# Last layer's keys and values projected in the third layer's output stage, their tiles loaded during the expert loop, norm and queries in one stage by block

## The chip, the cores and the metric

The kernel runs on one core of a Trainium2 chip. The core has five engines with a program each: TensorE (PE in the profile; PEld are its weight loads), VectorE (DVE), ScalarE (ACT), GpSimd (POOL) and SyncE (SP), which here issues DMAs and waits for them. They meet only at semaphores. The metric is the device time of one execution in microseconds.

## The reference, cut to what matters

The model is four layers of a gated cross-attention and a feed-forward part. `x` is 2048 tokens by 256 features, the context `ctx` 1601 tokens by 256. Each part is computed from the layer norm of `x` and added with a gate:

```
x = x + tanh(g_xattn[2]) * L2_xattn(layernorm(x), ctx)     # third layer
x = x + tanh(g_ffn[2])   * L2_ffn(layernorm(x))            # top 2 of 8 experts, and one shared
x = x + tanh(g_xattn[3]) * L3_xattn(layernorm(x), ctx)     # last layer
x = x + tanh(g_ffn[3])   * L3_ffn(layernorm(x))
```

The last layer's attention, with 16 heads of 16 features:

```
qh, kh, vh = split_heads(q @ Wq.T), split_heads(ctx @ Wk.T), split_heads(ctx @ Wv.T)
scores = einsum('bhqd,bhkd->bhqk', qh, kh) / sqrt(16)
attn   = softmax(scores, axis=1)                           # over the heads
out    = merge_heads(einsum('bhqk,bhkd->bhqd', attn, vh)) @ Wo.T
```

Its keys and values need the context and two weights, and nothing that an earlier layer computes.

## The kernel before

Activations lie transposed in SBUF (`xT`, `hT`, `ctxT`: 128 partitions, 2 chunks of features, 2048 columns). Tokens go in 4 blocks of 512 (`TB`, `TW`). The program is a row of phases: in one phase every engine runs its own instructions in program order, at its end all engines meet, and then SP clears the semaphores. So a phase lasts as long as its last engine, a DMA that SP waits for included. The order of the instructions is written out by hand; nothing is scheduled by a planner. A float32 product of 128x128 by 128x512 is two matmul rows in the trace.

The phases that the change touches, with their lines before:

- **Output stage** of the third layer (`xattn_l2`, L1814 to L1855). SP issues the loads of `b_o`, of `w_o` (1 MB) and of `attended` (4 DMAs of 2 MB, one a block, out of the scratch `o1024`). PE multiplies `w_o` by each block (64 products, L1835), ACT takes them out (L1845), DVE adds them to `xT` (L1854).
- **Expert loop**, the last phase of `ffn_l2` (L2026 to L2105): a loop over 4 blocks, 14 units in each. SP has no part in it.
- **Norm and projections** of the last layer (`normalise_and_project`, L573, called from `xattn_l3`). PE: means of all four blocks (L615), keys (`K.multiply`, L455), variances (L624), values (`V.multiply`, L534), the spread of 1/std (L631), queries (L455). ACT copies each product of keys or queries twice (L474, L475), DVE cuts it into three bfloat16 parts (`cut`, L490 to L494), SP stores the parts to scratch (L501). DVE copies the values out of PSUM (L552), SP stores them (L561).
- **Load phase** (first phase of `attention_over_heads`, L2133): SP loads the six parts of the keys (L2137, 16 partitions each) and the values (L2138) from scratch and waits for them; DVE writes one small table (L2143).
- **Attention loop** (L2144): 2 passes of 8 tiles of queries. It starts with the load of the first queries (L2183).

In `SplitProjection.multiply` PE waits for a free bank before each product, and the first banks are handed out by ACT, at the head of `take_out`:

```
act.sem_inc(value_ready, BANKS)
for sem in stored:
    act.sem_inc(sem, 16)
```

`BlockNorm` (L142) is the layer norm that the feed-forward parts use: mean, center, square, variance, root, invert, spread, scale, block by block, with buffers for two blocks.

Of the kernel before, what the change touches and what calls it, by code (L numbers as in the profile page):

```python
# [13 lines left out]
BF16 = mybir.dt.bfloat16  # L14
FP16 = mybir.dt.float16
I32 = mybir.dt.int32
ALU = mybir.AluOpType
# [123 lines left out]
class BlockNorm:  # L141
# [3 lines left out]
    MEAN, VAR, SPREAD = 0, 2, 4  # L145

    def __init__(self, nc, held, src, dst, gain=None, shift=None):
# [3 lines left out]
        self.rstd = tile(nc, held, "ln_rstd", [P, 2, P])  # L151

# [7 lines left out]
    def mean(self, pe, C, sems, b):  # L160
        mean_ready, centered, *_ = sems
        if b >= 2:
            pe.wait_ge(centered, b - 1)
        for c in range(DC):
            last = pe.matmul(C.bank(self.MEAN + b % 2), C.mean_w[:, :], self.src[:, c, self.cols(b)],
                             start=c == 0, stop=c == DC - 1)
        last.then_inc(mean_ready, 1)

    def variance(self, pe, C, sems, b):

        _, _, squared, var_ready, std_ready, *_ = sems
        pe.wait_ge(squared, b + 1)
        if b >= 2:
            pe.wait_ge(std_ready, b - 1)
        for c in range(DC):
            for j in range(TW // P):
                last = pe.matmul(C.ps[32 * j:32 * j + 32, self.VAR + b % 2, 0:P], C.mean_w[:, 0:32],
                                 self.sq[:, b % 2, c, j * P:(j + 1) * P], start=c == 0, stop=c == DC - 1)
        last.then_inc(var_ready, 1)

    def spread_out(self, pe, C, sems, b):
        rstd_ready, spread, scaled = sems[5:8]
        pe.wait_ge(rstd_ready, b + 1)
        if b >= 2:
            pe.wait_ge(scaled, b - 1)
        for j in range(TW // P):
            last = pe.matmul(C.ps[:, self.SPREAD + b % 2, j * P:(j + 1) * P], C.pick_block[:, j, :], self.rstd[:, b % 2, :],
                             start=j == 0, stop=j == TW // P - 1, skip_group_check=True)
        last.then_inc(spread, 1)

    def center(self, dve, C, sems, b):
        mean_ready, centered, *_ = sems
        dve.wait_ge(mean_ready, b + 1)
        dve.tensor_tensor(self.dst[:, :, self.cols(b)], self.src[:, :, self.cols(b)],
                          self.both(C.bank(self.MEAN + b % 2)), ALU.subtract).then_inc(centered, 1)
# [8 lines left out]
    def scale(self, dve, C, sems, b):  # L204
        centered, squared, spread, scaled = sems[1], sems[2], sems[6], sems[7]
        x = self.dst[:, :, self.cols(b)]
        dve.wait_ge(centered, b + 1)
        dve.wait_ge(squared, b + 1)
        dve.wait_ge(spread, b + 1)
        dve.tensor_tensor(x, x, self.both(C.bank(self.SPREAD + b % 2)), ALU.mult).then_inc(scaled, 1)  # L210
# [8 lines left out]
    def root(self, act, C, sems, b):  # L219
        var_ready, std_ready, rstd_ready = sems[3:6]  # L220
        act.wait_ge(var_ready, b + 1)
        if b >= 2:
            act.wait_ge(rstd_ready, b - 1)
        act.activation(self.std[:, b % 2, :], C.ps[:, self.VAR + b % 2, 0:P], ACT.Sqrt, bias=C.eps[:, :]).then_inc(std_ready, 1)
# [192 lines left out]
class SplitProjection:  # L417
# [85 lines left out]

    def all_stored(self, sp, sems):
        for sem in sems[4:]:
            sp.wait_ge(sem, 16 + 16 * self.passes * (self.tiles_a_pass // self.SLOTS))
# [61 lines left out]
def normalise_and_project(nc, C, src, split, q, k, v, gain=None, shift=None, loads=()):  # L568
# [5 lines left out]
    with ExitStack() as held:  # L574
# [11 lines left out]
        with phase(nc, *names) as (block, weights_in, mean_ready, centered, squared, var_ready, std_ready, rstd_ready,  # L586
# [59 lines left out]
            def _(dve):  # L646
# [20 lines left out]
                Q.cut(dve, q_sems)  # L667

# [647 lines left out]
def features(dram):  # L1316

    return dram.rearrange("(c p) t -> p c t", p=P)
# [470 lines left out]
def xattn_l2(nc, C, A, W):  # L1789
# [20 lines left out]
    with ExitStack() as held:  # L1810
        aT = tile(nc, held, "attended", [P, ic, T])
        w_o = tile(nc, held, "w_o", [P, ic, D])
        b_o = tile(nc, held, "b_o", [P, DC])

        with phase(nc, "w_in", "in0", "in1", "in2", "in3", "product_ready", "biased") as (
                block, w_in, in0, in1, in2, in3, product_ready, biased):
            block_in = (in0, in1, in2, in3)

            @block.sync
# [20 lines left out]
            def _(act):  # L1840
                act.wait_ge(w_in, 32)
# [7 lines left out]
            def _(dve):  # L1849
                for b in range(TB):  # L1850
# [64 lines left out]
def ffn_l2(nc, C, A, W):  # L1915
# [13 lines left out]
    with ExitStack() as held:  # L1929
# [96 lines left out]
        with phase(nc, "h_psum", "silu_ready", "hid_step", "out_psum", "out_done", "spread_psum") as (  # L2026
                block, h_psum, silu_ready, hid_step, out_psum, out_done, spread_psum):
# [82 lines left out]
def attention_over_heads(nc, C, q_scr, k_scr, v_scr, out):  # L2110
# [12 lines left out]
    with ExitStack() as held:  # L2123
        k_st = tile(nc, held, "k_heads", [P, heads, S], BF16)
        q_st = tile(nc, held, "q_heads", [P, 2, heads, QW], BF16)
        v_st = tile(nc, held, "v_heads", [P, KT, heads, 32])
# [200 lines left out]
def xattn_l3(nc, C, A, W):  # L2327
    heads, dh = 16, 16
    with ExitStack() as held:
        w = tile(nc, held, "w_qkv", [P, 3, DC, D])  # L2330
        normalise_and_project(
            nc, C, C.xT, SPLIT3, (w[:, 0], dh ** -0.5, None, W["q256"]), (w[:, 1], 1.0, None, W["k256"]),
            (w[:, 2], heads, dh, 32, None, W["v0"]),
            loads=[(w[:, n], features(A["L3_xattn_" + k])) for n, k in enumerate(("Wq", "Wk", "Wv"))])
    attention_over_heads(nc, C, W["q256"], W["k256"], W["v0"], C.hT)
    with ExitStack() as held:
# [5 lines left out]
                   op0=ALU.mult, op1=ALU.add))  # L2342

# [75 lines left out]
STAGES = [xattn_l0, ffn_l0, xattn_l1, ffn_l1, xattn_l2, ffn_l2, xattn_l3, ffn_l3]  # L2419
# [29 lines left out]
```

## Time and profile before

| what | value |
|---|---|
| time, median of 3 runs | 5466.66 us (5465.03 to 5467.91) |
| profiled execution | 5462.57 us |
| its span, first to last instruction | 5460.9 us |
| granted TensorE clock, mean over the span | 0.881 |

The profiled execution is one of its own: it lies 4.09 us (0.07%) under the median of the other runs. Its span leaves 1.67 us outside the first and last instruction. The granted clock is given as a share of 2.4 GHz; a stretch at 0.50 ran at the lower level, 1.2 GHz, and one between is a mix of the two.

### The profile page before, as it was taken

What the parts mean: (1) busy time and instruction counts of PE and PEld (TensorE: products, weight loads), DVE (VectorE), ACT (ScalarE), POOL (GpSimd) and SP (SyncE); (2) the same over time, 40 slices, a digit from 0 to 9 for tenths busy, and PEclk for the clock granted to TensorE, in tenths of its full rate; (3) what the DMA queues carried; (4) which work ended last, traced back from release to release, by engine and by line L of the source; (5) the groups of instructions that cost most, each with busy time, mean ns of one, the idle gap of its engine ahead of it and who ended that gap; (6) DMA issues with size and microseconds to landing.
All of it is one profiled execution on the core that took longest, in us unless ns stands there. A gap on an engine that the chain in (4) does not pass through costs nothing. (4 is left out here: it accounts for less than half of the span.)

```text
span 5460.9 us, 70878 instructions
## 1 busy us (share of the span) xinstructions
PE 4413.0 (81%) x26306; PEld 1856.5 (34%) x26306; DVE 3641.1 (67%) x5210; ACT 2201.0 (40%) x3346; POOL 1736.2 (32%) x1087
## 2 busy tenths in 40 slices
PE   5897996637899888788999899978984777677775
PEld 2232332313222336432222222234432444344443
DVE  6886887564777121347777677722245999899995
ACT  1676775202466412433555455511122333233331
POOL 0000000010000000004666566610004888688882
PEclk7898998868899889898999999998996877787777
DMA  4111010002100003242020202030024000000000
GB/s 126 27 29 25 17 28 24 0 0 67 33 16 10 20 5 108 94 148 59 20 51 20 51 20 51 20 116 0 0 82 66 7 8 9 9 8 6 9 6 21
DMA packets 198910, 193.57 MB, mean 35 GB/s; under 512 B 66603, under 2 KB 170475, under 8 KB 197944
## 3 DMA queue, kind: packets, MB, share of 16 engines
q1 hardware_dynamic: 198584, 189.25, 13.3%
q8 instruction: 201, 3.29, 0.3%
q14 instruction: 125, 1.02, 0.1%
HBM read 122.71 MB, written 59.89 MB: 33 GB/s over the span
## 5 line engine op out<-in xcount | busy, mean ns | idle before, releaser
L1219 ACT ACTIVATE a2e_st<-ps,fp_cols 128x512 f32<-128x512 f32 (+1 forms) x832 | 534.1, 685 | 466.1 <-PE ps L1086 465.6
L2267 ACT ACTIVATE e_heads<-ps 128x1024 f32<-128x1024 f32 (+1 forms) x416 | 403.0, 1020 | 778.7 <-PE ps L2223 778.7
L898 DVE TENSOR_REDUCE a2mx_part<-ps 128x1 f32<-128x512 f32 x1088 | 587.2, 569 | 186.3 <-PE ps L880 185.4
L1015 POOL TENSOR_TENSOR a2acc<-a2acc,a2e_st 128x1536 f32<-128x1536 f32 (+1 forms) x176 | 619.9, 3522 | 262.9 <-ACT a2e_st L1219 260.6
L2320 POOL TENSOR_TENSOR sum_a<-e_heads 128x1024 f32<-128x1024 f32 (+1 forms) x208 | 489.2, 2352 | 617.9 <-ACT e_heads L2267 617.1
L2324 POOL TENSOR_TENSOR sum_a<-sum_a 128x512 f32<-128x512 f32 (+5 forms) x624 | 509.9, 817 | 48.9
L2212 PE MATMUL ps<-q_heads,k_heads 96*128 96x128 bf16 (+1 forms) x3328 | 313.1, 253 | 252.1 <-ACT e_heads L2267 165.3
L1086 PE MATMUL ps<-a2q_st,a2k_st 128*128 128x512 f16 (+3 forms) x1664 | 484.0, 383 | 14.3 <-issue 9.4
L898 DVE TENSOR_REDUCE a0mx_part<-ps 128x1 f32<-128x512 f32 (+1 forms) x816 | 424.6, 565 | 100.1 <-PE ps L880 96.8
L2303 DVE TENSOR_TENSOR e_heads<-e_heads,ps 128x2048 f32<-128x2048 f32 (+1 forms) x208 | 475.6, 2287 | 7.2
L1111 PE MATMUL ps<-a2e_st,a2v_st 128*64 128x512 f32 (+1 forms) x1664 | 448.8, 618 | 0.0
L880 PE MATMUL ps<-a0k_st,a0q_st 102*128 102x512 bf16 x1088 | 354.9, 353 | 76.4 <-DMA a0q_st<-no_maxima 42.8
L2223 PE MATMUL ps<-max_top,neg_identb 128*128 128x512 bf16 (+1 forms) x832 | 296.5, 493 | 141.8 <-DVE max_top L2293 94.7
L880 PE MATMUL ps<-a2k_st,a2q_st 128*128 128x512 f16 x1088 | 373.0, 350 | 31.7 <-DMA a2q_st<-scr_q 27.0
L2282 DVE TENSOR_REDUCE max_top<-ps 128x128 bf16<-128x2048 f32 (+1 forms) x138 | 316.0, 2290 | 102.1 <-PE ps L2212 99.8
L2212 PEld LDWEIGHTS ps<-q_heads,k_heads 96*128 96x128 bf16 (+1 forms) x3328 | 237.4, 115 | 415.4 <-ACT e_heads L2267 313.4
L898 DVE TENSOR_REDUCE a1mx_part<-ps 128x1 f32<-128x512 f32 (+1 forms) x512 | 268.7, 570 | 95.9 <-PE ps L880 90.8
L1086 PE MATMUL ps<-a0q_st,a0k_st 99*128 99x512 bf16 (+1 forms) x832 | 306.6, 389 | 24.7 <-issue 14.4
L410 POOL PARTITION_ALL_REDUCE fp_all<-fp_max x12 | 4.1, 389 | 1002.3 <-DVE fp_max L386 1002.3
L1219 ACT ACTIVATE a1e_st<-ps,fp_cols 128x512 f32<-128x512 f32 (+1 forms) x416 | 261.1, 686 | 129.7 <-PE ps L1086 128.8
L2235 PE MATMUL ps<-e_heads,v_heads 128*32 128x128 f32 x6656 | 295.0, 333 | 8.3 <-DVE e_heads L2303 8.3
L1221 ACT ACTIVATE a0e_st<-ps,pad_col 128x512 f32<-128x512 f32 x384 | 240.8, 687 | 99.7 <-PE ps L1086 98.8
(367 smaller groups left out, 6621.3 us busy)
## 6 DMA issues: line engine op xcount, KB each, us to landing
w<-in_L_ffn_w SPq DMA_DIRECT2D x16, 1024.0 KB, 7.4
a2q_st<-scr_q SPq DMA_DIRECT2D x54, 256.0 KB, 4.8
a2k_st<-scr_k SPq DMA_DIRECT2D x15, 800.5 KB, 11.2
a2v_st<-scr_v SPq DMA_DIRECT2D x5, 1664.0 KB, 19.0
scr_k<-k_part SPq DMA_DIRECT2D x32, 256.0 KB, 2.4
scr_q<-q_part SPq DMA_DIRECT2D x32, 256.0 KB, 2.4
scr_o<-a2on SPq DMA_DIRECT2D x32, 256.0 KB, 2.1
attended<-scr_o SPq DMA_DIRECT2D x4, 2048.0 KB, 17.2
```

What stands on the lines that cost most here:

```text
L880: pe.matmul(C.ps[:, SMAX + count % SMAX_N, 0:chunk_cols(c)], q_st[0:max_rows, s % Q_SLOTS, 0, j, d * P:(d + 1) * P], k_st[0:max_rows, s // ...
L898: last = dve.tensor_reduce(to, src, AX.X, ALU.max)
L1015: eng.tensor_tensor(a, first, e_st[0:kw, t % E_SLOTS, heads_, :], ALU.add).then_inc(mine, 1)
L1086: last = pe.matmul(to, k_st[0:r, s // TB, ch, j, ks], q_st[0:r, s % Q_SLOTS, ch, j, :], start=ch == 0, stop=ch == m_chunk)
L1111: last = pe.matmul(C.ps[64 * (j % 2):64 * (j % 2) + 64, PV + n, :], v[:, j, :], e[:, j, :], **flags)
L1219: last = act.activation(to, src, ACT.Exp, scale=exp_scale[0:kw, :])
L2212: last = pe.matmul(to[:, i, :], k_st[0:R, h, kt * P:kt * P + kw], q_st[0:R, n % 2, h, :], start=i % HG == 0, stop=True, skip_group_check=True)
L2267: act.activation(e_st[0:kw, u % E_SLOTS, HP * half:HP * half + HP, :], half_unit(u, half), ACT.Exp).then_inc(exp_done, 1)
L2282: dve.tensor_reduce(m, all_heads(u), AX.XY, ALU.max).then_inc(max_done, 1)
L2303: dve.tensor_tensor(e, e, r, ALU.mult).then_inc(p_done, 1)
L2320: pool.tensor_tensor(a, e[:, 0:8, :], e[:, 8:16, :], ALU.add).then_inc(sum_step, 1)
L2324: pool.tensor_tensor(a[:, 0:n, :], a[:, 0:n, :], a[:, n:2 * n, :], ALU.add).then_inc(sum_step, 1)
```

## The change

The keys and values of the last layer move ahead of the third layer's output products: `K` and `V` are built in the output stage, SP loads their weights first, PE multiplies keys, then values, then `w_o`. The four loads of `attended` move from SP's queue to ACT's, at the head of ACT's program. The tiles `k_heads` and `v_heads` live in a new class `HeadTiles`; SP fills them in the expert loop's phase. The norm of the last layer is a `BlockNorm` in banks 4 to 7, and the queries of a block are multiplied, taken out, cut and stored behind the norm of that block, in banks 0 to 3 (`normalise_and_query`, new). Its buffers for variance and spread are one bank each (`narrow`). The load phase keeps DVE's small table only.

```
+        w_kv = tile(nc, held, "w_kv_last", [P, 2, DC, D])
+        K = SplitProjection(nc, held, "k", C.ctxT, w_kv[:, 0], SPLIT3, 1.0, None, W["k256"])
+        V = ValueProjection(nc, held, w_kv[:, 1], 16, 16, 32, None, W["v0"])
...
             @block.sync
             def _(sp):
+                for n, k in enumerate(("Wk", "Wv")):
+                    sp.dma_start(w_kv[:, n], features(A["L3_xattn_" + k])).then_inc(kv_w_in, 16)
...
                 sp.dma_start(w_o[:, :, :], features(A["L2_xattn_Wo"])).then_inc(w_in, 16)
-                for b in range(TB):
-                    t = slice(b * TW, (b + 1) * TW)
-                    sp.dma_start(aT[:, :, t], features(W["o1024"])[:, :, t]).then_inc(block_in[b], 16)
+                K.store(sp, k_sems)
+                V.store(sp, v_sems)
+                K.all_stored(sp, k_sems)
+                V.all_stored(sp, v_sems)
 
             @block.tensor
             def _(pe):
+                pe.wait_ge(kv_w_in, 32)
+                K.multiply(pe, C, k_sems)
+                pe.wait_ge(k_sems[1], K.all_out)
+                V.multiply(pe, C, v_sems)
+                pe.wait_ge(v_sems[1], KT * V.halves)
                 pe.wait_ge(w_in, 32)
...
             @block.scalar
             def _(act):
+                for b in range(TB):
+                    t = slice(b * TW, (b + 1) * TW)
+                    act.dma_start(aT[:, :, t], features(W["o1024"])[:, :, t]).then_inc(block_in[b], 16)
+                K.take_out(act, C, k_sems)
                 act.wait_ge(w_in, 32)
...
             @block.vector
             def _(dve):
+                K.cut(dve, k_sems)
+                V.take_out(dve, C, v_sems)
...
+            @block.sync
+            def _(sp):
+                heads_kv.load(sp, W, kv_in)
+
             def first_used(b, u):
...
+            @block.tensor
+            def _(pe):
+                N.mean(pe, C, n_sems, 0)
+                N.mean(pe, C, n_sems, 1)
+                for b in range(TB):
+                    N.variance(pe, C, n_sems, b)
+                    if b + 2 < TB:
+                        N.mean(pe, C, n_sems, b + 2)
+                    N.spread_out(pe, C, n_sems, b)
+                    if b == 0:
+                        pe.wait_ge(weights_in, 16 * len(loads))
+                    if b:
+                        pe.wait_ge(scaled, b)
+                        Q.multiply_block(pe, C, q_sems, b - 1)
+                pe.wait_ge(scaled, TB)
+                Q.multiply_block(pe, C, q_sems, TB - 1)
...
+                for b in range(TB):
+                    N.invert(dve, n_sems, b)
+                    if b + 2 < TB:
+                        N.center(dve, C, n_sems, b + 2)
+                    N.scale(dve, C, n_sems, b)
+                    if b:
+                        Q.cut_block(dve, q_sems, b - 1)
+                Q.cut_block(dve, q_sems, TB - 1)
...
+                for b in range(TB):
+                    N.root(act, C, n_sems, b)
+                    if b + 2 < TB:
+                        N.square(act, n_sems, b + 2)
+                    if b:
+                        Q.take_out_block(act, C, q_sems, b - 1)
+                Q.take_out_block(act, C, q_sems, TB - 1)
...
-        with phase(nc, "kv_in") as (block, kv_in):
-            @block.sync
-            def _(sp):
-                for n, (_, part) in enumerate(PRODUCTS):
-                    sp.dma_start(k_st[n * dh:(n + 1) * dh], k_scr[part, :, 0:S].rearrange("(h d) t -> d h t", d=dh)).then_inc(kv_in, 16)
-                sp.dma_start(v_st[:, :, :, :], v_scr).then_inc(kv_in, 16)
-                sp.wait_ge(kv_in, 16 * (len(PRODUCTS) + 1))
-
+        with phase(nc) as (block,):
```

ACT's program in the output stage, before (L1845 takes out the products of `w_o`; L985 is the end of the loop ahead of it, L67 the end of the phase):

```order
L985 COMPARE_AND_BRANCH
L1839 UNCONDITIONAL_BRANCH
L1845 ACTIVATE hT<-ps,b_o 128x512 x8
L67 UNCONDITIONAL_BRANCH
L271 UNCONDITIONAL_BRANCH
```

The same place in the changed kernel (L1978 are the loads of `attended`, L480 and L481 the two copies of a product of the keys, in a loop):

```order
L1106 COMPARE_AND_BRANCH
L1974 UNCONDITIONAL_BRANCH
L1978 DMA attended<-scr_o 128x8x512 x4
L471 UNCONDITIONAL_BRANCH
L471 ISA
L475 ISA
L480 ACTIVATE k_part<-ps 128x512
L481 ACTIVATE k_val<-ps 128x512
```

Four DMA issues now stand on ACT ahead of everything else in this phase, and the loop that takes out the keys stands between them and the take-out of `w_o`.

DVE's program in the norm and projections of the last layer, before, from the end of the keys' loop on (L541 and L552 fill the values, L660 scales the norm, L490 to L494 cut the queries):

```order
L480 COMPARE_AND_BRANCH
L654 RECIPROCAL ln_rstd<-ln_std 128x512
L541 MEMSET values 128x2048
L552 COPY values<-ps 128x16x16 x13
L660 TENSOR_TENSOR hT<-hT,ps 128x512 x8
L480 UNCONDITIONAL_BRANCH
L480 ISA
L486 REGISTER_ALU
L490 TENSOR_TENSOR q_rest<-q_val,q_part 128x512
```

In the changed kernel, from the scale of block 0 on (L208 inverts, L200 centers, L216 scales; L545 to L549 cut the queries of a block):

```order
L216 TENSOR_TENSOR hT<-hT,ps 128x2x512
L208 RECIPROCAL ln_rstd<-ln_std 128x128
L200 TENSOR_TENSOR hT<-xT,ps 128x2x512
L216 TENSOR_TENSOR hT<-hT,ps 128x2x512
L545 TENSOR_TENSOR q_rest<-q_val,q_part 128x512
L547 CAST q_part<-q_rest 128x512
L549 TENSOR_TENSOR q_part<-q_rest,q_part 128x512
L545 TENSOR_TENSOR q_rest<-q_val,q_part 128x512
L547 CAST q_part<-q_rest 128x512
L549 TENSOR_TENSOR q_part<-q_rest,q_part 128x512
L208 RECIPROCAL ln_rstd<-ln_std 128x128
L216 TENSOR_TENSOR hT<-hT,ps 128x2x512
```

The values are gone from this place, and the inversion of block 2 (the second L208 row) stands behind the cut of block 0's queries; block 3's stands in the same way behind the cut of block 1's.

SP's program at the load of the heads' tiles, before (L70 to L73 clear the semaphores of the phase ahead):

```order
L73 ISA x33
L69 UNCONDITIONAL_BRANCH
L2134 UNCONDITIONAL_BRANCH
L2137 DMA k_heads<-scr_k 16x16x1601 x6
L2138 DMA v_heads<-scr_v 128x6656
L67 UNCONDITIONAL_BRANCH
L70 UNCONDITIONAL_BRANCH
L73 ISA
```

In the changed kernel (L2183 is SP's part of the expert loop's phase, L743 and L555 its part of the norm and queries):

```order
L2183 UNCONDITIONAL_BRANCH
L2065 DMA k_heads<-scr_k 16x16x1601 x6
L2066 DMA v_heads<-scr_v 128x6656
L67 UNCONDITIONAL_BRANCH
L70 UNCONDITIONAL_BRANCH
L73 ISA x7
L69 UNCONDITIONAL_BRANCH
L740 UNCONDITIONAL_BRANCH
L743 DMA w_q<-in_L_xattn_Wq 128x2x256
L555 DMA scr_q<-q_part 128x3x512 x8
```

The load stands one phase earlier, and nothing stands ahead of it in its phase.

## Rows read from the trace of the kernel before

**Rows 1.** Windows by stage: PE, PEld, DVE, ACT, POOL busy, granted clock, DMA share, GB/s.
```profile
3590.57:3661.28 70.71, 56.58 (x129) 24.84 (x129) 6.01 (x8) 5.50 (x8) 0.00 (x0) 0.90 0.37 134
3715.85:4018.36 302.51, 302.36 (x720) 132.59 (x720) 75.73 (x110) 38.58 (x60) 0.00 (x0) 0.99 0.00 0
4020.65:4090.25 69.60, 55.21 (x156) 28.49 (x156) 48.00 (x79) 23.57 (x38) 0.00 (x0) 0.92 0.42 151
4090.25:4145.51 55.26, 0.00 (x0) 0.00 (x0) 0.20 (x1) 0.20 (x1) 0.00 (x0) 0.50 0.99 151
```

**Rows 2.** SP's waits around the load phase: total us, times, longest.
```profile
SPq L67 <- DMA v_heads<-scr_v: 48.8, 1, 48.8
```

**Rows 3.** SP's DMA issues in time: start, us, count.
```profile
3591.53 12.44 SPq L1826 DMA_DIRECT2D attended<-scr_o  x4
...
4093.40 2.28 SPq L2138 DMA_DIRECT2D v_heads<-scr_v  x1
4145.51 5.79 SPq L2183 DMA_DIRECT2D q_heads<-scr_q  x12
```

**Rows 4.** Line L1826: issue ns (min/median/max), starts; then issue to landing.
```profile
L1826 SPq DMA_DIRECT2D attended<-scr_o x4: 582/3220/5295, 3591.5 to 3598.7; - x4
...
DMA to landing us min/median/max: 10.6/17.2/19.7
```

**Rows 5.** PE in the output stage, in time: start, us, idle before.
```profile
3602.28 56.57 PE L1835 MATMUL ps<-attended,w_o 128*128 128x512 f32 x128 [17.38 <-DMA attended<-scr_o]
```

**Rows 6.** PE in the norm and projections, in time.
```profile
4020.65 8.80 PE L615 MATMUL ps<-xT,mean_w 128*128 128x512 f32 x16 [2.44 <-PEq L69]
4030.97 13.99 PE L455 MATMUL ps<-ctxT,w_qkv 128*128 x32 [1.52 <-ACTq L462]
...
4054.53 9.72 PE L534 MATMUL ps<-w_qkv,ctxT 128*128 128x256 f32 x36 [4.04 <-DVE values L552]
```

**Rows 7.** DVE in the norm and projections, in time.
```profile
4047.92 0.69 DVE L494 TENSOR_TENSOR k_part<-k_rest,k_part 128x512 bf16<-128x512 f32 x1
...
4052.25 1.76 DVE L541 MEMSET values<- 128x2048 f32 x1 [0.38 <-issue]
...
4064.36 0.42 DVE L552 COPY values<-ps 128x256 f32<-128x256 f32 x1 [0.44 <-PE ps L534]
...
4084.35 0.69 DVE L494 TENSOR_TENSOR q_part<-q_rest,q_part 128x512 bf16<-128x512 f32 x1
```

**Rows 8.** Groups of 4030.9 to 4090: busy us, mean ns, idle before.
```profile
L490 DVE TENSOR_TENSOR q_rest<-q_val,q_part 128x512 f32<-128x512 f32 x8 | 5.5, 686 | 0.6 <-ACT q_val L475 0.6
...
L474 ACT ACTIVATE q_part<-ps 128x512 bf16<-128x512 f32 x8 | 4.8, 597 | 25.8 <-PE ps L455 25.8
L475 ACT ACTIVATE q_val<-ps 128x512 f32<-128x512 f32 x8 | 4.7, 591 | 0.0
...
L492 DVE CAST q_part<-q_rest 128x512 bf16<-128x512 f32 x8 | 3.4, 426 | 0.3
```

**Rows 9.** A block norm in the third layer (3661 to 3682), in time.
```profile
3669.01 0.95 DVE L202 RECIPROCAL ln_rstd<-ln_std 128x128 f32<-128x128 f32 x1 [2.80 <-ACT ln_std L224]
3676.70 1.16 DVE L210 TENSOR_TENSOR hT<-hT,ps 128x1024 f32<-128x1024 f32 x1
...
3676.84 1.16 PE L187 MATMUL ps<-ln_rstd,pick_block 128*128 128x128 f32 x8 [0.60 <-DVE ln_rstd L202]
```

**Rows 10.** Windows of 2 us, columns as in rows 1.
```profile
4022.00:4024.00 2.00, 2.00 (x3) 0.67 (x2) 0.42 (x1) 0.00 (x0) 0.00 (x0) 0.50 0.98 321
...
4056.00:4058.00 2.00, 2.00 (x6) 1.56 (x6) 0.85 (x2) 0.00 (x0) 0.00 (x0) 0.50 1.01 380
...
3606.00:3608.00 2.00, 2.00 (x6) 0.85 (x5) 0.00 (x0) 0.00 (x0) 0.00 (x0) 1.00 1.05 387
...
3620.00:3622.00 2.00, 2.00 (x6) 0.95 (x5) 0.00 (x0) 0.00 (x0) 0.00 (x0) 1.00 0.00 0
```

**Rows 11.** DMA issues of the whole run: count, KB each, median us to landing.
```profile
w_qkv<-in_L_xattn_Wk SPq DMA_DIRECT2D x2, 256.0 KB, 3.0
```

More of the change, by code:

```diff
@@ L502, in store, with block_tiles, multiply_block @@
                              self.part[:, n % self.SLOTS, :, :]).then_inc(stored[n % self.SLOTS], 16)
+    def block_tiles(self, b):
+        return [(b * self.outs + m, m) for m in range(self.outs)]
+    def multiply_block(self, pe, C, sems, b):
+        product_ready, value_ready, *_ = sems
+        for n, m in self.block_tiles(b):
+            if n >= BANKS:
+                pe.wait_ge(value_ready, n - BANKS + 1)
+            for k in range(DC):
+                last = pe.matmul(C.bank(n % BANKS), self.w[:, k, m * P:(m + 1) * P], self.src[:, k, b * TW:(b + 1) * TW],
+                                 start=k == 0, stop=k == DC - 1)
+            last.then_inc(product_ready, 1)
@@ new lines, in take_out_block @@
+    def take_out_block(self, act, C, sems, b):
+        product_ready, value_ready, top_ready, _, *stored = sems
+        for n, m in self.block_tiles(b):
+            slot = n % self.SLOTS
+            act.wait_ge(product_ready, n + 1)
+            if n >= self.SLOTS:
+                act.wait_ge(stored[slot], 16 * (n // self.SLOTS))
+            args = {"func": ACT.Copy, "scale": self.scale}
+            act.activation(self.part[:, slot, 0, :], C.bank(n % BANKS), **args).then_inc(top_ready, 1)
+            act.activation(self.val[:, slot, :], C.bank(n % BANKS), **args).then_inc(value_ready, 1)
@@ new lines, in cut_block @@
+    def cut_block(self, dve, sems, b):
+        _, value_ready, top_ready, split_step, *_ = sems
+        for n, m in self.block_tiles(b):
+            slot = n % self.SLOTS
+            v, p, left = self.val[:, slot, :], self.part[:, slot], self.rest[:, n % 2, :]
+            done = n * self.steps
+            dve.wait_ge(top_ready, n + 1)
+            dve.wait_ge(value_ready, n + 1)
+            dve.tensor_tensor(left, v, p[:, 0, :], ALU.subtract).then_inc(split_step, 1)
+            dve.wait_ge(split_step, done + 1)
+            dve.tensor_copy(p[:, 1, :], left).then_inc(split_step, 1)
+            dve.wait_ge(split_step, done + 2)
+            dve.tensor_tensor(p[:, 2, :], left, p[:, 1, :], ALU.subtract).then_inc(split_step, 1)
@@ new lines, in store_block, with blocks_stored @@
+    def store_block(self, sp, sems, b):
+        split_step, stored = sems[3], sems[4:]
+        for n, m in self.block_tiles(b):
+            sp.wait_ge(split_step, (n + 1) * self.steps)
+            sp.dma_start(self.scratch[:, m * P:(m + 1) * P, b * TW:(b + 1) * TW].rearrange("n p t -> p n t"),
+                         self.part[:, n % self.SLOTS, :, :]).then_inc(stored[n % self.SLOTS], 16)
+    def blocks_stored(self, sp, sems):
+        for slot in range(self.SLOTS):
+            sp.wait_ge(sems[4 + slot], 16 * len(range(slot, TB * self.outs, self.SLOTS)))
@@ L1912, in _, with __init__, load, ffn_l2 @@
                 dve.tensor_tensor(gates, score[:, :, :], wide(best[:, :, :]), ALU.mult)
-def ffn_l2(nc, C, A, W):
+class HeadTiles:
+    def __init__(self, nc, held):
+        self.k = tile(nc, held, "k_heads", [P, 16, S], BF16)
+        self.v = tile(nc, held, "v_heads", [P, KT, 16, 32])
+    def load(self, sp, W, kv_in):
+        for n, (_, part) in enumerate(SPLIT3.products):
+            sp.dma_start(self.k[16 * n:16 * n + 16], W["k256"][part, :, 0:S].rearrange("(h d) t -> d h t", d=16)).then_inc(kv_in, 16)
+        sp.dma_start(self.v[:, :, :, :], W["v0"]).then_inc(kv_in, 16)
+        sp.wait_ge(kv_in, 16 * (len(SPLIT3.products) + 1))
+def ffn_l2(nc, C, A, W, heads_kv):
     experts, ff = 8, 192
@@ L2123, in attention_over_heads @@
     with ExitStack() as held:
-        k_st = tile(nc, held, "k_heads", [P, heads, S], BF16)
+        k_st, v_st = heads_kv.k, heads_kv.v
         q_st = tile(nc, held, "q_heads", [P, 2, heads, QW], BF16)
-        v_st = tile(nc, held, "v_heads", [P, KT, heads, 32])
         neg_ident = tile(nc, held, "neg_identb", [P, P], BF16)
@@ L2324, in _, with xattn_l3, out_l3 @@
                         pool.tensor_tensor(a[:, 0:n, :], a[:, 0:n, :], a[:, n:2 * n, :], ALU.add).then_inc(sum_step, 1)
-def xattn_l3(nc, C, A, W):
-    heads, dh = 16, 16
+def xattn_l3(nc, C, A, W, heads_kv):
     with ExitStack() as held:
[L2330 to L2335, printed above, removed]
+        w = tile(nc, held, "w_q", [P, DC, D])
+        normalise_and_query(nc, C, C.xT, SPLIT3, (w, 16 ** -0.5, None, W["q256"]), [(w[:, :, :], features(A["L3_xattn_Wq"]))])
+    attention_over_heads(nc, C, W["q256"], heads_kv, C.hT)
+def out_l3(nc, C, A):
     with ExitStack() as held:
@@ L2342, in xattn_l3, with ffn_l2_and_xattn_l3 @@
                    op0=ALU.mult, op1=ALU.add))
+def ffn_l2_and_xattn_l3(nc, C, A, W):
+    with ExitStack() as held:
+        heads_kv = HeadTiles(nc, held)
+        ffn_l2(nc, C, A, W, heads_kv)
+        xattn_l3(nc, C, A, W, heads_kv)
+    out_l3(nc, C, A)
 def ffn_l3(nc, C, A, W):
```

67 lines of the change are left out of this document (49 added, 18 removed).

## The prediction

> **What bounds the kernel now.** I read the windows by stage first [rows 1]. Four stretches carry the change: 70.71 us of output stage, 302.51 of expert loop, 69.60 of norm and projections, 55.26 of load. In the load phase no engine does more than 0.20 us of work, while the DMA engines are busy for a share of 0.99. SP's waits say for what: 48.8 us for `v_heads` [rows 2]; the last issue ends at 4095.68, so the load has landed at 4144.5, and the next phase begins 1.0 us later [rows 3]. In the expert loop PE is busy for 302.36 of 302.51 us and the DMA engines do nothing. So 55 us of pure transfer stand beside 302 us in which the DMA engines are free.
>
> The output stage is PE's: 128 matmuls in 56.57 us behind a wait of 17.38 us for `attended` [rows 5]. The norm and projections are a chain through PE, ACT and DVE; PE is busy for 55.21 of 69.60 us, DVE for 48.00 [rows 1].
>
> **The load, moved.** It starts with the expert loop's phase, where SP has nothing ahead of it, and needs about 54 us of 302. If that cover were gone, the rest of it would stand at the loop's end. Does it slow the loop? Beside transfers at 387 GB/s PE started 6 matmuls in 2 us, and 6 without any [rows 10]. I price this at nothing. What is left of the load phase is DVE's 0.20 us and the change of phases, 1.0 us as above: 1.3 us. Gain: 55.3 - 1.3 = **54.0 us** (bounds 52 to 54).
>
> **The output stage, longer.** All offsets are from the phase's start, 3590.57.
> - *Start of the keys.* PE's first product waits for banks that ACT hands out behind its four DMA issues. The trace shows no issue on ACT. On SP the four took 12.44 us, singly 0.58 to 5.30 [rows 4]: the issue is held until earlier transfers have moved, and 5.4 us is what 2 MB need at 387 GB/s [rows 10]. SP ended them 13.4 us into the phase, behind `w_o` (1 MB). On ACT `w_o` is not ahead in the queue but moves at the same time, with 0.5 MB of new weights. Bounds: 4 x 0.58 = 2.3 us if ACT is never held, some 14 if it gets its share behind SP's 1.6 MB. I take SP's 13.4 and start the keys at 13.5.
> - *Keys.* 32 matmuls took 13.99 us [rows 6]. They now follow an idle stretch. The 128 matmuls of `w_o` did so too: 59.0 us from their start to the next phase's first matmul (3661.28, the stretch's end), 2.4 of it behind the last of them. At the 0.43 us apiece of the keys, 55.0, the whole would have been 57.3, so the cold start costs some 1.7. End: 13.5 + 14.0 + 1.7 = 29.2.
> - *Cut and values.* Before, the keys' products ended at 4044.96 and DVE's last cut at 4048.61, 3.6 us later [rows 6, 7]. Then the inversion stood there, which is gone; the memset takes 0.38 + 1.76, and from its end to the last copy it was 4064.78 - 4054.01 = 10.8 [rows 7]. End: 29.2 + 3.6 + 2.1 + 10.8 = 45.7. Stores lie beside this; each tile has four slots.
> - *Then `w_o`.* `attended` has long landed (some 26 us for its 8.4 MB and the weights at 387 GB/s), so the 17.38 us of wait are gone. 45.7 + 0.2 + 57.3 = 103.2 to the next phase's first matmul, against 70.7 before. Loss: **32.5 us**; by the bounds for ACT 23 to 36, the upper with 3 us for stores that share the DMA engines with `attended`.
>
> **Norm and queries by block.** Offsets from PE's first matmul. A block norm of the third layer shows the lead-in [rows 9]: its first inversion ended at 3669.96, 8.7 us after its first matmul at 3661.28. Then by the code: spread 0 (1.16), scale 0 (1.16), inversion 1 (0.95), spread 1 (1.16), and the queries of block 0 start at 13.2. Variance 1, mean 3 and center 3 lie beside these.
>
> A block's queries are 8 matmuls, a quarter of 13.99: 3.5 us, end 16.7. Its last tile then needs two copies on ACT (1.1) and a cut on DVE (0.69 + 0.43 + 0.69), 3.0 with handovers [rows 8]. And here stands a wait that is new: DVE's inversion of block 2 stands behind the cut of block 0, PE's spread behind that inversion, and the queries of block 1 behind that spread. So the cut ends at 19.7, inversion 20.7, spread 21.9; queries 1 end at 25.4, cut 28.4, spread 3 at 30.6. Queries 2 and 3 run back to back: 37.6, last cut 40.6. PE stands idle twice for about 3.4 us.
>
> To this comes the clock. After 2.44 us of idle time at the head of this stage the granted clock fell to 0.50 for a while [rows 10], and the 16 matmuls took 8.80 us [rows 6] instead of 6.9: 1.9 us. After 4.04 us of waiting for DVE it fell again at 4056 [rows 6, 10]. I add 0.9 for the head, half of that loss, since part of it lies beside the first center, and 1.9 for each of the two gaps: 45.3. From DVE's last cut to the next phase it was 4090.25 - 4085.04 = 5.2 [rows 7], the last store and its landing. Stage: 50.5 us instead of 69.60. Gain: **19.1 us**; without the clock's part 23, and with all four blocks of queries at 1.2 GHz (14 instead of 3.8) 9.
>
> **Sum.** -54.0 + 32.5 - 19.1 = -40.6 us. The profiled execution of 5462.57 would be 5422.0. The median of the runs lies 4.1 us above it, and from 5466.66 it is **5426.1 us**. The bounds of the terms, each with the others as taken: 23 to 36 for the output stage give 5416.6 to 5429.6, the query stage 5422 to 5436; all good ends together -54 + 23 - 23, 5413; all bad ends -52 + 36 - 9, 5442.
>
> A page speaks on the first of the terms. In "DMA: Bandwidth & Descriptors" of the Trainium skill, the section "Issuing engines are not separate DMA queues" says that issuing from several engines only saves the sequencer's time to initiate, "which is usually small relative to the DMA itself". By that ACT would be free at once and the sum would be near rival A. The row of 12.44 us on SP is not small, and where the page and the row differ I follow the row.
>
> **Rivals.**
> - *A. ACT is not held.* The keys start when their weights have landed: 3.0 us after an issue [rows 11], with two more issues about 4. That is 9.5 earlier than taken, and the stage's end moves with it: 5416.6. For it: ACT's queue is empty, and the first issue took 0.58 on SP. Against: the median of the four was already 3.22 [rows 4], and only `w_o`'s 1 MB stood ahead of them.
> - *B. The query stage runs at 1.2 GHz after its first gap.* PE waits for DVE and ACT as long as it multiplies there. All four blocks at the lower level: 10.2 more, 5436. For it: both gaps of 2.4 and 4.0 us were followed by 0.50 [rows 10]. Against: the first of them cost 1.9 us in all, so the clock came back within the 16 matmuls. [...]
> - *C. Slower: the output products run at the lower clock.* `w_o` now follows a stage of small products that wait for DVE. If its 128 matmuls ran at 0.86 us instead of 0.43, that is +55 us, and the time would be 5481. It decides from 95 of the 128 matmuls on (40.6 / 0.43). Against: behind the wait for `attended` the clock was at 1.00 by 3606 [rows 10], and nothing in these matmuls is new.
> - *D. It does not do what it says.* The load could lie in the loop and be paid there: the loop would have to become 41 us longer, 13%, and the time about 5467. Against: [rows 10], and 302 us for 54.
>
> **How the numbers follow.** The forecast as worked out (within 6 us) has 0.60, A 0.14, B 0.14, C 0.05, D 0.03; 0.04 remain for gains above all bounds. A measurement of this kernel tells about 0.2%, 11 us, from no change. The forecast, A and B are all faster by 30 us or more: with the rest 0.91. Same: 0.04, D and parts of C. Slower: 0.05. The range reaches over A, B and the good and bad ends of the bounds: 5410 to 5445.
>
> **What would show it.** In the profile after: no phase of 48.8 us with SP waiting for `v_heads`; from the last cut to the first load of `q_heads` 6 to 7 us instead of 60. The expert loop 302 to 303 us with DMA in its first sixth. In the output stage four DMA issues on ACT of together 10 to 14 us, the first matmul of the keys right behind them, the first of `w_o` near 46 us and without a wait for a DMA. In the query stage two idle times of PE of 3 to 4 us before L193 with DVE's inversion as their end, and a length of 48 to 53 us. I am wrong if ACT's issues are short, if the clock stays low, or if the loop pays for the load.

## The result, and the profile after

The changed kernel took 5429.98 us (median of 4 runs, 5425.98 to 5431.06) and the kernel before, timed beside it, 5465.84: a ratio of 0.9933 [0.9918, 0.9947], some 36 us faster. The profiled execution took 5429.43 us with a span of 5427.7, 33.2 less than before; the mean clock was 0.886.

The windows by stage (us, then PE, PEld, DVE, ACT, POOL busy, granted clock, DMA share, GB/s) answer to [rows 1]; the loop's is cut to its first 302 us:

```profile
3591.59:3699.99 108.40, 85.85 (x212) 42.15 (x212) 27.05 (x46) 14.06 (x24) 0.00 (x0) 0.89 0.43 153
3755.43:4057.90 302.47, 301.21 (x708) 132.42 (x720) 76.14 (x111) 38.57 (x60) 0.00 (x0) 0.99 0.18 28
4059.77:4111.47 51.70, 34.55 (x144) 17.79 (x144) 27.20 (x37) 15.45 (x25) 0.00 (x0) 0.83 0.19 66
4111.47:4112.53 1.06, 0.00 (x0) 0.00 (x0) 0.19 (x1) 0.21 (x1) 0.00 (x0) 0.50 0.00 0
```

The load phase fell from 55.26 to 1.06 us. The loop now carries the transfers (a DMA share of 0.18 where there was 0.00); from its first matmul to the next stage's it is 4059.77 - 3755.43 = 304.3 us, before 4020.65 - 3715.85 = 304.8. Norm and queries take 51.70 where they took 69.60 with keys and values among them. The output stage, to the next phase's first matmul, takes 3700.03 - 3591.59 = 108.4 instead of 70.7.

SP's waits answer to [rows 2]: the wait for `v_heads` is as long as before, but it lies in the loop's phase.

```profile
SPq L67 <- DMA v_heads<-scr_v: 49.3, 1, 49.3
```

SP's issues answer to [rows 3]: the heads are loaded from 3754.89 on, and the first load of queries follows 1.06 us behind the query stage.

```profile
3754.89 3.08 SPq L2065 DMA_DIRECT2D k_heads<-scr_k  x6
3758.01 2.26 SPq L2066 DMA_DIRECT2D v_heads<-scr_v  x1
...
4112.53 5.80 SPq L2334 DMA_DIRECT2D q_heads<-scr_q  x12
```

The output stage, PE in time, then ACT, then DVE (start, us, what it does, idle before and its end). They answer to [rows 5, 6] and show the chain that the prediction sums:

```profile
3606.82 17.03 PE L461 MATMUL ps<-ctxT,w_kv_last 128*128 x32 [20.90 <-ACTq L468]
3626.20 5.41 PE L592 MATMUL ps<-w_kv_last,ctxT 128*128 128x256 f32 x16 [2.35 <-ACT k_val L481]
3632.30 8.21 PE L592 MATMUL ps<-w_kv_last,ctxT 128*128 128x256 f32 x36 [0.69 <-DVE values L610]
3641.52 55.20 PE L1970 MATMUL ps<-attended,w_o 128*128 128x512 f32 x128 [1.01 <-DVE values L610]
3700.03 3.24 PE L171 MATMUL ps<-xT,mean_w 128*128 128x512 f32 x7 [3.31 <-PEq L69]
```

```profile
3591.56 15.09 ACTq L1978 DMA_DIRECT2D attended<-scr_o  x4
...
3621.28 0.60 ACT L480 ACTIVATE k_part<-ps 128x512 bf16<-128x512 f32 x1 [3.16 <-DMA scr_k<-k_part]
...
3623.02 0.60 ACT L480 ACTIVATE k_part<-ps 128x512 bf16<-128x512 f32 x1 [0.66 <-DMA scr_k<-k_part]
```

```profile
3628.95 0.69 DVE L500 TENSOR_TENSOR k_part<-k_rest,k_part 128x512 bf16<-128x512 f32 x1
3630.02 1.76 DVE L599 MEMSET values<- 128x2048 f32 x1 [0.38 <-PE ps L592]
...
3637.17 0.42 DVE L610 COPY values<-ps 128x256 f32<-128x256 f32 x1 [1.50 <-DMA scr_v<-values]
...
3641.04 0.42 DVE L610 COPY values<-ps 128x256 f32<-128x256 f32 x1 [0.24 <-DMA scr_v<-values]
```

ACT issued for 15.09 us, PE waited for ACT's queue (L468 hands out the banks) until 15.2 us into the phase, and two copies of ACT waited 3.8 us for stores of the keys. The output products start 49.9 us into the phase, and behind the values, not behind a DMA.

The four issues of ACT by themselves (ns, min/median/max; us to landing), to set beside [rows 4]:

```profile
L1978 ACTq DMA_DIRECT2D attended<-scr_o x4: 511/2796/8890, 3591.6 to 3597.8; - x4
...
DMA to landing us min/median/max: 10.5/20.6/24.6
```

PE in the norm and queries, with three idle times that DVE's inversion ends, and DVE's inversion of block 2 right behind the cut:

```profile
4070.21 1.98 PE L193 MATMUL ps<-ln_rstd,pick_block 128*128 128x128 f32 x8 [2.05 <-DVE ln_rstd L208]
...
4076.13 3.60 PE L520 MATMUL ps<-hT,w_q 128*128 128x512 f32 x8
...
4083.83 1.95 PE L193 MATMUL ps<-ln_rstd,pick_block 128*128 128x128 f32 x8 [3.52 <-DVE ln_rstd L208]
4085.57 4.52 PE L520 MATMUL ps<-hT,w_q 128*128 128x512 f32 x8
...
4094.18 2.05 PE L193 MATMUL ps<-ln_rstd,pick_block 128*128 128x128 f32 x8 [3.52 <-DVE ln_rstd L208]
4096.02 7.84 PE L520 MATMUL ps<-hT,w_q 128*128 128x512 f32 x16
```

```profile
4082.22 0.69 DVE L549 TENSOR_TENSOR q_part<-q_rest,q_part 128x512 bf16<-128x512 f32 x1
4082.83 0.95 DVE L208 RECIPROCAL ln_rstd<-ln_std 128x128 f32<-128x128 f32 x1
```

The spread behind each idle time took 1.95 to 2.05 us, against 1.16 in [rows 9], and the queries of block 1 took 4.52 where those of block 0 took 3.60. Windows of 2 us show the granted clock of these places (columns as above):

```profile
4070.00:4072.00 2.00, 1.79 (x8) 1.68 (x8) 1.23 (x2) 0.74 (x1) 0.00 (x0) 0.59 0.00 0
4084.00:4086.00 2.00, 2.00 (x9) 1.91 (x10) 0.09 (x1) 0.00 (x0) 0.00 (x0) 0.50 0.50 173
4086.00:4088.00 2.00, 2.00 (x4) 0.79 (x3) 1.13 (x1) 0.00 (x0) 0.00 (x0) 0.65 0.00 0
...
4098.00:4100.00 2.00, 2.00 (x6) 0.92 (x5) 0.06 (x1) 1.08 (x2) 0.00 (x0) 1.00 0.00 0
```

### The profile page after: what moved, and what is told of

It is laid out like the page before. It is cut to its first block and busy times, and to the rows that moved or that the text cites. A ratio compares the mean times of both kernels' runs of the same rounds, so it can differ in the third digit from the quotient of the medians.

```text
span 5427.7 us, 70923 instructions
## 1 busy us (share of the span) xinstructions
PE 4416.8 (81%) x26366; PEld 1862.8 (34%) x26378; DVE 3640.4 (67%) x5205; ACT 2201.7 (41%) x3349; POOL 1735.9 (32%) x1087
## 5 line engine op out<-in xcount | busy, mean ns | idle before, releaser
L2433 DVE TENSOR_REDUCE max_top<-ps 128x128 bf16<-128x2048 f32 (+1 forms) x138 | 315.9, 2289 | 47.8 <-PE ps L2363 45.4
```

The lines of the kernel that those rows point to most:

```text
L2433: dve.tensor_reduce(m, all_heads(u), AX.XY, ALU.max).then_inc(max_done, 1)
```

## The experiments

The theory was the sum of the prediction. Its rivals stand at three points: whether the load is free in the loop, whether ACT's hold sets the length of the output stage, and whether waits for DVE and the clock set that of the query stage. Offsets in the output stage are from SP's first issue in it.

**The load in a phase of its own again.** Undoes this one part; everything else stays.

```
-            @block.sync
-            def _(sp):
-                heads_kv.load(sp, W, kv_in)
-
             def first_used(b, u):
...
-        with phase(nc) as (block,):
+        with phase(nc, "kv_in") as (block, kv_in):
+            @block.sync
+            def _(sp):
+                heads_kv.load(sp, W, kv_in)
```

> The changed kernel, with the load of k_heads and v_heads back in its own phase ahead of the attention loop; all else stays. If the load is free in the expert loop (theory): the phase of 1.06 us becomes 55 us, the expert loop keeps its 304.3 us up to the next phase's first matmul, and the time is 54 us above the changed kernel, near 5484 and thus 18 us above the kernel before. If the loop pays part of it (rival): the expert loop gets shorter by that part, and the time is less than 54 us above.

Measured: 5483.29 us, ratio 1.0035 [1.0022, 1.0048]. The window of the phase (columns as above):

```profile
4110.58:4165.43 54.85, 0.00 (x0) 0.00 (x0) 0.20 (x1) 0.21 (x1) 0.00 (x0) 0.50 0.99 152
```

The loop without the load took 304.87 us from first matmul to first matmul, with it 304.34. So the load costs the loop nothing, and without this part the change is a loss: what the output stage pays is more than the query stage gains.

**The load four times over.** SP loads the same tiles four times in the loop's phase.

```
-        for n, (_, part) in enumerate(SPLIT3.products):
...
+        for turn in range(4):
+            for n, (_, part) in enumerate(SPLIT3.products):
...
+            sp.wait_ge(kv_in, 16 * (len(SPLIT3.products) + 1) * (turn + 1))
```

> The changed kernel, with k_heads and v_heads loaded four times over in the expert loop, each time waited for. Theory (the loop's 304 us are free for DMA): SP waits for some 4 x 52 = 208 us, and the loop keeps its 304.3 us up to the next phase's first matmul. Rival (transfers slow the loop a little): it grows by four times what one load costs; 4 us or more would be seen.

Measured, one run: 5426.66 us. The window of the loop:

```profile
3760.00:4056.00 296.00, 295.36 (x701) 130.06 (x712) 75.66 (x110) 38.56 (x60) 0.00 (x0) 1.00 0.73 111
```

With the DMA engines busy for 0.73 of the loop PE is still busy for 295.36 of 296.00 us, and from first matmul to first matmul the loop takes 304.2 us, as with one load (304.3). The loop would hide four times what it hides now.

**Two loads of `attended` behind the keys.** Two of the four stay at ACT's head, two follow its take-out of the keys.

```
-                for b in range(TB):
+                def load_block(b):
...
+                for b in range(2):
+                    load_block(b)
                 K.take_out(act, C, k_sems)
+                for b in range(2, TB):
+                    load_block(b)
```

> The changed kernel, with ACT issuing two loads of attended at the head of the output stage and two behind the take-out of the keys. Theory (ACT's issues hold the banks and so the keys): the first matmul of the keys comes some 4 to 5 us into the phase instead of 15.2, and the stage of 108.4 us is 10 to 12 shorter, the time near 5419. Rival (the keys would be held anyway, by their weights or by stores that share the DMA engines): the start moves, but the end of the values by under 4 us.

**All four behind the keys.** The same edit with `range(0)` and `range(0, TB)`.

> The changed kernel, with all four loads of attended issued behind the take-out of the keys. Theory: keys start at 4 to 5 us as in the run with two loads late, and since no load of attended shares the DMA engines, ACT's wait for a store of the keys (3.8 us in all in the changed kernel) falls to some 1 us as in the kernel before; the output products may then wait up to 3 us for the first block; stage 10 to 13 us shorter, time near 5418. Rival (the store wait has nothing to do with attended): ACT's wait for the stores stays at 3 us or more.

Measured: 5429.38 us, ratio 0.9938 [0.9924, 0.9951], and 5429.16 us, ratio 0.9936 [0.9921, 0.9951]. Neither can be told from the changed kernel; the stages take 107.2 and 107.9 us. The hold was real. Two loads by themselves keep ACT for 1.14 us, where the third and the fourth of four took 5.00 and 8.89:

```profile
3589.82 1.14 ACTq L1978 DMA_DIRECT2D attended<-scr_o  x2
```

The keys now start 8.1 and 3.8 us into the phase instead of 15.2, and what they wait for is their weights. ACT's waits for stores of the keys fell from 3.8 us to 1.7 and to none, so the loads of `attended` ahead of them were the cause. But the products of `w_o` start 48.7 and 46.8 us into the phase, not much before the 49.9 of the changed kernel. DVE's waits with all loads late, and PE in time, show why:

```profile
DVE values L610 <- DMA scr_v<-values: 14.8, 8, 7.9
```

```profile
3593.84 15.95 PE L461 MATMUL ps<-ctxT,w_kv_last 128*128 x32 [9.44 <-DMA w_kv_last<-in_L_xattn_Wv]
...
3625.19 5.35 PE L592 MATMUL ps<-w_kv_last,ctxT 128*128 128x256 f32 x16 [5.56 <-DVE values L610]
...
3636.88 57.81 PE L1970 MATMUL ps<-attended,w_o 128*128 128x512 f32 x128 [4.74 <-DVE values L610]
```

The tile of the values has four slots. DVE may write a slot again only when its store has landed, and the stores (256 KB each) now move beside the 8 MB of `attended`: they landed after 5.5 us in the median instead of 2.3, and DVE's waits for them grew from 4.2 to 14.8 us. Behind its wait of 4.74 us PE also ran at a granted clock of 0.50 up to 3642, so the products of `w_o` took 57.81 us instead of 55.20. My theory of a gain of about 10 us by the hold alone fell; a new one took its place: the transfer of `attended` overlaps with stores wherever it is put here, and the tile that is stored in few slots beside it waits.

**All four late, and thirteen slots for the values.** The tile gets one slot for each of the 13 stores; its ones are written once, at the head of DVE's program, where DVE waits anyway.

```
+class AllValues(ValueProjection):
+
+    SLOTS = KT
+
+    def ones(self, dve, sems):
+        dve.memset(self.out[:, :, :, :], 1.0).then_inc(sems[2], 1)
+        dve.wait_ge(sems[2], 1)
...
             @block.vector
             def _(dve):
+                V.ones(dve, v_sems)
                 K.cut(dve, k_sems)
```

> All four loads of attended behind the take-out of the keys, and the values with 13 slots instead of 4, so that DVE never waits for a store; DVE writes the ones at the head of its program instead of between the cut and the copies. Theory (what kept the stage long in the two runs with late loads was DVE's wait for the stores of the values, 11 to 15 us, beside the transfer of attended): the values end some 33 us into the phase instead of 50, and the stage is 15 to 17 us shorter than 108.4, the time near 5414. Rival (the output products then wait for attended itself): the stage gets shorter by under 8 us, with a wait for a DMA ahead of the first output product.

Measured: 5412.27 us, ratio 0.9902 [0.9885, 0.9919]. PE in time, and the DMA issues of the stage (count, KB each, median us to landing):

```profile
3596.74 15.93 PE L461 MATMUL ps<-ctxT,w_kv_last 128*128 x32 [9.56 <-DMA w_kv_last<-in_L_xattn_Wv]
3613.84 11.49 PE L592 MATMUL ps<-w_kv_last,ctxT 128*128 128x256 f32 x52 [1.18 <-ACT k_val L481]
3625.85 55.20 PE L1987 MATMUL ps<-attended,w_o 128*128 128x512 f32 x128 [0.52 <-DVE values L640]
```

```profile
attended<-scr_o ACTq DMA_DIRECT2D x4, 2048.0 KB, 24.2
scr_v<-values SPq DMA_DIRECT2D x13, 256.0 KB, 15.2
```

In the changed kernel the stores of the values landed 2.3 us after their issue in the median, here 15.2, and DVE no longer waits for them. The stage takes 92.0 us instead of 108.4.

**Thirteen slots alone.** The control: the same tile, the loads at ACT's head as in the changed kernel.

> The changed kernel with thirteen slots for the values and their ones written at DVE's head, and the four loads of attended still at the head of ACT. If the 16 us of the late loads with thirteen slots need both edits, the keys still start about 15 us into the phase, the values end about 46 us into it (49.9 in the changed kernel, 33.0 with both edits), the stage takes about 104 us and the whole is near 5426. The rival, that the slots alone bring the 16 us, has the values end near 35 us and the whole near 5413.

Measured: 5425.41 us, ratio 0.9920 [0.9904, 0.9937]; by the profile the stage takes 106.9 us, 1.5 less, and the last copy of the values ends 47.8 us into it, 2 later than I had expected. PE starts the keys at 14.8, still behind ACT's queue, and ACT's waits (us in total, times, longest) show the stores of the keys, as in the other runs with the loads at ACT's head (3.8 to 5.5 us in all):

```profile
ACT k_part L480 <- DMA scr_k<-k_part: 5.3, 2, 4.4
```

The stores of the values landed after 3.3 us in the median: with the same thirteen slots it is the late loads that make it 15.2. So late loads alone give 0.5 us by the stage, slots alone 1.5, both together 16.4. The six profiles that leave this stage as it is, the changed kernel's among them, lie between 107.9 and 108.5 us, so the 0.5 is within their spread. The slots alone leave ACT's hold and the stores of the keys beside `attended`; the late loads alone bring the stores of the values beside it.

**The norm of all blocks first, narrow banks.** The queries of all blocks follow the norm of all blocks; spread and variance keep one bank each. The cut shows PE's part; DVE and ACT follow the same order.

```
-                    N.spread_out(pe, C, n_sems, b)
...
+                        N.spread_out(pe, C, n_sems, b - 1)
+                N.spread_out(pe, C, n_sems, TB - 1)
+                pe.wait_ge(weights_in, 16 * len(loads))
+                for b in range(TB):
+                    pe.wait_ge(scaled, b + 1)
+                    Q.multiply_block(pe, C, q_sems, b)
```

> The changed kernel, with the norm of all four blocks ahead of the four blocks of queries in the last stage, in the order of the third layer's block norm, on PE, ACT and DVE. Theory (DVE's inversion behind the cut makes two gaps on PE and with them lowers the clock): no gap of 3.5 us before L193, granted clock 1.00 through the queries, the stage 42 us instead of 51.7, the time 9 to 10 us under the changed kernel, near 5420. Rival (the overlap of queries with the norm is worth more than the gaps): stage as long or longer, time at or above 5430.

Measured: 5424.99 us, ratio 0.9928 [0.9915, 0.9942]; the stage takes 47.7 us, not 42. The one spread bank is the reason: PE waits for DVE's scaling before the next spread, longest in the first row here, and the clock falls behind it: the next two spreads take 2.05 and 2.04 us instead of 1.16, and the queries 15.66.

```profile
4075.52 1.13 PE L193 MATMUL ps<-ln_rstd,pick_block 128*128 128x128 f32 x8 [2.54 <-DVE hT L216]
...
4078.15 2.05 PE L193 MATMUL ps<-ln_rstd,pick_block 128*128 128x128 f32 x8 [0.69 <-DVE hT L216]
...
4083.53 15.66 PE L520 MATMUL ps<-hT,w_q 128*128 128x512 f32 x32
```

**The same with two banks for each.** `BlockNorm(..., first_bank=2)` without `narrow`.

> The norm of all blocks ahead of the queries, as in the run with the norm first, but with two banks each for variance and spread (banks 2 to 7; the means' banks are free again when the queries use them). In the run with the norm first PE waited 4.7 us for DVE's scale ahead of three spreads, which one bank for the spread brings, and the stage was 47.7 us. Theory: these waits go, the queries start some 20 us into the stage instead of 24.2, and the stage is 42 to 44 us, the time near 5421. Rival (the scales are waited for in any case, by the queries): stage 46 us or more.

Measured: 5419.49 us, ratio 0.9921 [0.9904, 0.9938]; the stage takes 42.0 us. Between its first matmul and the queries PE's longest wait is 1.01 us, and the queries run at full speed:

```profile
4077.70 1.16 PE L193 MATMUL ps<-ln_rstd,pick_block 128*128 128x128 f32 x8 [0.78 <-DVE ln_rstd L208]
4078.70 13.90 PE L520 MATMUL ps<-hT,w_q 128*128 128x512 f32 x32
```

**PE kept busy in its two waits.** Eight matmuls more of `mean_w` ahead of the spreads of blocks 2 and 3, into a bank that nobody reads; the order stays that of the changed kernel.

```
+                    if b >= 2:
+                        pe.wait_ge(n_sems[1], TB)
+                        for n in range(4):
+                            pe.matmul(C.bank(BANKS), C.mean_w[:, :], C.xT[:, 0, 0:TW], start=True, stop=True)
```

> The changed kernel, with four products of no use (8 matmuls into a mean bank that nobody reads any more) ahead of the spreads of blocks 2 and 3, where PE stands idle for 3.5 us each. Theory (the gaps lower the clock, and that costs about 1.8 us a gap): the spreads and queries behind the gaps run at 1.00, 8 matmuls of queries 1 in 3.6 us instead of 4.5, the stage 2 to 4 us shorter than 51.7. Rival (the fall of the clock has nothing to do with the gaps, or the fillers delay the spread by as much): the stage is 51 to 54 us.

Measured, one run: 5424.78 us; the stage takes 48.4 us. DVE's inversions come as late as before, but behind the filled waits:

```profile
4081.81 1.16 PE L193 MATMUL ps<-ln_rstd,pick_block 128*128 128x128 f32 x8
4082.80 3.60 PE L520 MATMUL ps<-hT,w_q 128*128 128x512 f32 x8
```

That is 1.16 and 3.60 instead of 1.95 and 4.52, and behind the second wait 1.16 and 7.03 instead of 2.05 and 7.84: 1.7 us of clock a gap, besides its length.

The stage's 48.4 us by themselves do not show this. The seven profiles that keep the order of the changed kernel without the filling lie between 48.4 and 51.8 us. PE waits three times in each, before the first spread and behind two cuts, and the clock does not fall each time: three falls in four profiles (51.7 to 51.8 us), two in two (50.0 and 50.1), one in the run with the load taken four times (48.4). There the first gap of 3.52 us cost nothing:

```profile
4082.96 1.16 PE L193 MATMUL ps<-ln_rstd,pick_block 128*128 128x128 f32 x8 [3.52 <-DVE ln_rstd L208]
4083.95 3.60 PE L520 MATMUL ps<-hT,w_q 128*128 128x512 f32 x8
```

So a fall costs some 1.7 us wherever it comes. Behind the two cuts it came in 13 of 14 waits without the filling and in none of two with it; the filled kernel ran once, and its one fall stands before the first spread. Without any fall the stage would take some 51.7 - 3 x 1.7 = 46.6 us (an estimate); so of the 9.7 us that the norm first with two banks gains, about 5 are clock and the rest is the length of the waits.

**Both gains together.** Late loads, thirteen slots, norm first with two banks each.

> The norm of all blocks first with wide banks, the loads of attended behind the keys' take-out, and thirteen slots for the values, together. If the two gains are independent, the output stage takes about 92 us (108.4 in the changed kernel) and the query stage about 42 (51.7), so the whole is near 5404 us, 26 below the changed kernel and about 62 below the kernel before. The rival, that what one edit frees the other uses up (the later loads or the earlier end move a transfer into the query stage or the expert loop), gives less than 20 below the changed kernel, 5410 or more.

Measured: 5402.98 us (5398.93 to 5405.10), ratio 0.9883 [0.9867, 0.9900]: the fastest kernel here, some 27 us below the changed one. Windows of the output and the query stage:

```profile
3591.98:3683.91 91.93, 82.62 (x212) 40.83 (x212) 30.74 (x46) 14.19 (x24) 0.00 (x0) 0.96 0.50 180
4042.64:4084.61 41.97, 30.03 (x144) 14.66 (x144) 26.67 (x36) 15.45 (x25) 0.00 (x0) 0.92 0.24 82
```

The gains add up: 16.5 and 9.7 us by the stages, 27.0 by the medians.

## Why the prediction was right, and where it was off

The forecast was 5426.1 us, the measurement 5429.98. In the profiled execution I had 5422.0 and it was 5429.4. That the medians lie only 3.9 us apart is in part chance: the profiled execution before lies 4.1 us under its median, which I carried over, and this one 0.55. The 7.4 us by the prediction's steps:

- **The load:** -54.0 forecast, -54.2 measured. Both the price (an empty phase of 1.06 us) and the cover (the loop) are shown, by the load put back and by the load taken four times. Rival D is out.
- **The output stage:** +32.5 forecast, +37.7 measured. This term was mis-sized, and most of the miss is here. *Start of the keys:* ACT was held as [rows 4] had SP, for 15.09 us instead of 13.4 or so, and the keys started at 15.2 instead of 13.5: +1.7. *Keys and cut:* from the first product of the keys to the last cut it took 22.8 us instead of 14.0 + 1.7 + 3.6 = 19.3. With all loads late, where ACT waits for no store, it took 19.4; so the 3.5 more are the waits for stores of the keys, which I had named in the upper bound only ("stores that share the DMA engines with `attended`"). PE's 17.03 us for the keys, 1.3 over the forecast, do not add to this: in the five other profiles of this stage the keys took 15.4 to 15.6 us, and the last cut still came 37.6 to 37.9 us into the phase, here 38.1. *Values:* 9.7 us from the memset's end instead of 10.8, though DVE waited 4.2 us there for stores in four slots. *Output products:* 58.6 us from the last copy of the values to the next phase's first matmul instead of 57.5; the pause behind them was 3.31 us, 2.4 before. Together 1.7 + 3.5 - 1.1 + 1.1 = 5.2. Those stores belonged into the sum, not only into its bound.
- **Rival A** is refuted twice: ACT is held, and an earlier start of the keys is not worth the 9.5 us that it was given, since the stores of the values take up the time. It needs the thirteen slots as well; both together are worth 16.4. The Trainium skill, "DMA: Bandwidth & Descriptors", section "Issuing engines are not separate DMA queues", says that the DMAs of all engines run on the same DMA engines and interleave. The runs agree: stores that SP issued, with thirteen slots in both cases, landed after 15.2 us instead of 3.3 when ACT's loads were issued late and ran beside them. That initiating is "usually small" holds here for two issues (1.14 us) and not for four (15.09).
- **Norm and queries:** -19.1 forecast, -17.9 measured. The two waits behind the cut were 3.52 us each (3.4 forecast), and their clock 1.7 each (1.9). That both lowered the clock was likely but not sure, as the run with the load taken four times shows. The first 8 matmuls took 5.37 us, 3.4 at the higher clock, and the first inversion ended 10.4 us into the stage instead of 8.7, 0.9 of which I had added for the head. Unforeseen was a third wait: 2.05 us before the first spread, with the clock at 0.59 behind it; that spread, variance 1 and mean 3 took 1.98, 1.08 and 2.28 us, where the same matmuls at the higher clock took 1.16, 0.64 and 1.98: 1.6 us. I had let variance 1 and mean 3 lie beside the scaling; at the lower clock they ended later than DVE did, and spread 1 stood behind them. The queries of block 0 started 16.4 us into the stage instead of 14.1, the 0.9 for the head included: +2.3. From there to the last cut it took 0.2 less than forecast, and from the last cut to the end 4.3 us instead of 5.2.
- **Rival B** (all queries at 1.2 GHz) did not occur: the queries of block 1 took 4.52 us and those of 2 and 3 together 7.84, where 7.0 each would be 14 for two blocks. The clock was back at 1.00 by 4098. **Rival C** (slow output products) did not either: 128 in 55.20 us, 0.43 apiece.
- **Around the stages:** the stage began 1.0 us later, 0.8 us more lie between it and the loop, 0.5 less in the loop and 0.2 less behind. No run here shows what makes differences this small. 5.2 + 1.2 - 0.2 + 1.0 + 0.8 - 0.5 - 0.2 = 7.3.

Two figures of the prediction are off without changing much. The keys' 13.99 us are 0.437 us a matmul and not 0.43, by which the cold start would come out at 0.6 us instead of 1.7; the 0.43 is right for the output products (55.20 / 128). And the query stage without the clock's part gives 23.8 us, not 23.

What stays open: what holds the third and fourth issue (5.00 and 8.89 us) where the first took 0.51; the prediction's "until earlier transfers have moved" is argued from the sizes, not shown. Nor do the traces show why one of the waits of 3.52 us was followed by no fall of the clock.

## What to carry to other kernels

A transfer that stands alone in a phase is worth its full length when it moves under a loop that computes only; check the cover by taking the transfer several times. Work that moves beside a large load pays where its own small stores come back for reuse: give such a tile a slot for each store, and put the large load behind the first products, both at once, since here either edit alone moved the wait and gained 1.5 us or less by the stage. And a chain that makes TensorE wait for a cut, block after block, pays for most waits once more in clock, some 1.7 us each here: 9.7 of 51.7 us came back by finishing the norm of all blocks, in two banks each, before the first query.

## What was not expected of the hardware

- Four loads of 2 MB held the engine that issued them, SP for 12.44 us and ACT for 15.09, and everything behind them on ACT waited, the handing out of banks included. Two loads at a time held ACT for 1.14 us.
- A store of 256 KB issued by SP landed after 2.3 us in the median in the changed kernel, which issues these stores from 3632.27 on, when the keys' products and most of `attended` are done. It landed after 3.3 us with thirteen slots alone, and after 15.2 with the same slots beside the late loads of `attended`.
- The granted clock fell behind idle times of TensorE of 2.05 and 3.52 us, and was at 1.00 again while the following 16 matmuls ran. In one execution it stayed at 1.00 behind a wait of 3.52 us.
